# A two-layer graph attention kernel: the pair chain and the flags one row block forward, and gathers that wait for no row block

**Profile.** One profiled execution on the slowest core, in us unless ns is written; L12 is line 12 of the kernel. 1 busy time (PEld: TensorE's weight loads), 2 busy tenths in 40 slices (PEclk: granted clock), 3 DMA queues, 4 the chain that ended last, 5 costly groups with the idle time before them and its releaser, 6 DMA issues.

```text
span 404.3 us, 5203 instructions
## 1 busy us (share of the span) xinstructions
PE 347.5 (86%) x1648; PEld 213.5 (53%) x1648; DVE 321.9 (80%) x813; ACT 199.5 (49%) x449; POOL 189.6 (47%) x178
## 2 busy tenths in 40 slices
PE   0899999999997987999999973588988999999970
PEld 0444645555443433788686842465545665665540
DVE  2999999967718886767878577679899999999771
ACT  3966864666230122555554431013444676677780
POOL 7777567777742000000000027788778778880000
PEclk9999999999999999899999985899999999999996
DMA  7999455437992023911211126666665666662013
GB/s 255 376 379 383 144 197 170 142 106 179 271 202 78 23 82 100 369 55 55 81 54 56 54 80 195 182 167 178 169 184 163 189 196 217 198 196 99 26 55 138
DMA packets 34757, 65.10 MB, mean 161 GB/s; under 512 B 15648, under 2 KB 16800, under 8 KB 32672
## 3 DMA queue, kind: packets, MB, share of 16 engines
q1 hardware_dynamic: 25632, 42.45, 31.4%
q0 software_dynamic: 9088, 22.20, 19.7%
HBM read 53.50 MB, written 8.52 MB: 153 GB/s over the span
## 4 chain that ended last, share of the span: by engine, by line
PE 38%; DVE 37%; POOL 8%; issue 5%; ACT 5%; DMA 4%; SPq 0%; DVEq 0%; ACTq 0%
PE ps L636 19%; PE ps L826 13%; POOL adjT L604 8%; DVE adjT L1979 8%; DMA arenaA<-in_x_dram 2%; DVE arenaC L1846 2%; DVE adjT L1844 2%; DVE ps L1904 2%; DVE ps L1897 2%; DVE arenaA L1910 2%; DVE arenaB L1302 2%; DVE stage L1969 2%; PE ps L618 2%; PE ps L815 2%; DVE arenaA L1314 1%
## 5 line engine op out<-in xcount | busy, mean ns | idle before, releaser
L636 PE MATMUL ps<-arenaB,adjT 128*128 128x512 f16 x512 | 116.0, 383 | 1.8 <-ACT adjT L999 0.8
L527 POOL DMA_INDIRECT pr<-in_adj_dram,aidx x79 | 82.8, 1048 | 29.8 <-issue 23.0
L604 POOL DMA_INDIRECT adjT<-seqtab,eidx x64 | 78.5, 1227 | 19.5 <-issue 19.5
L940 PE MATMUL ps<-adjT,stage 128*128 128x264 f32 x256 | 67.2, 410 | 19.8 <-DVE adjT L1979 12.0
L636 PEld LDWEIGHTS ps<-arenaB,adjT 128*128 128x128 f16 x512 | 49.5, 99 | 60.2 <-issue 3.8
L604 POOL DMA_INDIRECT adjT<-seqtab,near x16 | 21.5, 1341 | 115.6 <-DMA seqtab<-arenaA 110.9
L940 PEld LDWEIGHTS ps<-adjT,stage 128*128 128x128 f32 x256 | 49.2, 199 | 42.2 <-DVE ps L1904 23.2
L826 PE MATMUL ps<-stage 128*128 128x272 f32 x256 | 61.6, 394 | 0.0
L853 PE MATMUL ps<-adjT 128*128 128x512 f32 x120 | 54.1, 593 | 1.0 <-ACT ps L1119 1.0
L826 PEld LDWEIGHTS ps<-stage 128*128 128x128 f32 x256 | 47.8, 191 | 9.4 <-issue 0.3
L1979 DVE TENSOR_TENSOR adjT<-adjT 128x1024 f32<-128x1024 f32 (+2 forms) x35 | 47.9, 1372 | 1.9 <-ACT adjT L1215 1.9
(11 more groups left out here) (275 smaller groups left out, 488.2 us busy)
## 6 DMA issues: line engine op xcount, KB each, us to landing
stage<-in_adj_dram SPq DMA_DIRECT2D x16, 1024.0 KB, 6.1
seqtab<-arenaA SPq DMA_DIRECT2D x16, 264.0 KB, 2.0
arenaA<-in_x_dram SPq DMA_DIRECT2D x4, 1024.0 KB, 13.2
out_dram<-arenaC SPq DMA_DIRECT2D x16, 256.0 KB, 3.5
arenaB<-in_x_dram SPq DMA_DIRECT2D x1, 1536.0 KB, 10.7
pr<-in_adj_dram,aidx POOLq DMA_INDIRECT x79
arenaC<-in_L_gnn_Wq_dram SPq DMA_DIRECT2D x1, 1024.0 KB, 16.5
arenaC<-in_L_gnn_Wk_dram SPq DMA_DIRECT2D x1, 1024.0 KB, 19.8
```

The lines of the kernel that those rows point to most:

```text
L527: g.indirect_dma_start(out=avals[:, t:t + 1], out_offset=None, in_=adj_flat, in_offset=bass.IndirectOffsetOnAxis(ap=aidx[:, t:t + 1], axis ...
L604: g.indirect_dma_start(out=Grow[:, b % GR, k, :], out_offset=None, in_=seqtab, in_offset=bass.IndirectOffsetOnAxis(ap=source, axis=0)).the ...
L636: ins = t.matmul(bank(4 + b % 2), adjT[:, b, j, :], xsplit[:, w, j, :], start=(j == 0 and w == 0), stop=(j == NB - 1 and w == 1))
L940: ins = t.matmul(bank(2 * (b % 2) + c, HALF), ehot[:, b % 2, k - 1, :], Grow[:, b % GR, k, c * HALF:(c + 1) * HALF], start=False, stop=(k ...
```

**Starting point.**

- time, median of 3 runs: 403.57 us (401.91 to 403.63)
- time of the profiled execution: 406.12 us
- its span: 404.3 us
- PE (TensorE matmul) busy: 347.5 us, 86%
- DVE (VectorE) busy: 321.9 us, 80%
- ACT (ScalarE) busy: 199.5 us, 49%
- POOL (GpSimd) busy: 189.6 us, 47%
- L636, the products of the row blocks: 116.0 us
- L527, the gathers of `adj` at the pairs: 82.8 us, 29.8 us idle before them

**Task.**

```python
def _L0_gnn_ref(inst_feature, aggregator_matrix, rel_pair_index, Wq, bq, Wk, bk):
    sub, obj = rel_pair_index[:, 0], rel_pair_index[:, 1]      # 10000 pairs
    q = (inst_feature[sub] @ Wq.T + bq).reshape(-1, HEADS, DK)  # 8 heads of 64
    k = (inst_feature[obj] @ Wk.T + bk).reshape(-1, HEADS, DK)
    att = ((q * k).sum(-1) / np.sqrt(DK)).T.astype(inst_feature.dtype)
    scores = jnp.zeros((HEADS, n, n), dtype=inst_feature.dtype)
    scores = scores.at[:, sub, obj].set(att)
    scores = jnp.where(mask[None], -jnp.inf, scores)            # mask: adj is 0
    scores = scores.at[:, di, di].set(1e-07)
    attn = jax.nn.softmax(scores, axis=2)
    return (attn.sum(axis=0) / HEADS) @ inst_feature
...
def _L1_gnn_ref(x, adj, W_seq, a1, a2, W_out, b_out):
    seq = (x @ W_seq).reshape(N, H, DH)                         # 16 heads of 32
    scores = score1[:, :, None] + score2[:, None, :]            # seq . a1, seq . a2
    scores = leaky_relu(scores) + (1.0 - adj)[None, :, :] * MASK_VAL
    hidden = einsum('hij,jhd->ihd', softmax(scores), seq).reshape(N, D_IN)
    return elu(hidden @ W_out + b_out)
x = _layernorm(x + _L0_gnn_ref(x, adj, ...))
x = _layernorm(x + _L1_gnn_ref(x, adj, ...))
```

**Patch.** The gathers of a group wait for the landing of the group two back only, and no longer for a finished row block. VectorE lists row block 14 before `count_pairs`, and row block 15 before `match_pairs`. On TensorE the pieces of the pair chain move about one block forward. On the path with few pairs `pe_sum_flags` stands after step 6 of the last block, and `raise_flag` behind the first row sum.

```diff
--- before.py
+++ after.py
@@ -522,8 +522,6 @@
                 group = t // GROUP
                 if t % GROUP == 0 and group >= 2:
                     pool.wait_ge(c_av[group % 2], 16 * GROUP * (group // 2))
-                if t % GROUP == 0 and group >= 3:
-                    pool.wait_ge(ax_made, group - 1)
                 g.indirect_dma_start(out=avals[:, t:t + 1], out_offset=None, in_=adj_flat,
                                      in_offset=bass.IndirectOffsetOnAxis(ap=aidx[:, t:t + 1], axis=0)
                                      ).then_inc(c_av[group % 2], 16)
@@ -715,7 +713,7 @@
                     multiply(b, q * Q, (q + 1) * Q)
                     if q == 3 and b == 0:
                         turn_rows(2)
-            for b in range(2, NB - 2):
+            for b in range(2, 13):
                 if b == 3:
                     for k in range(4):
                         turn_weights(2 * k, 2 * k + 2)
@@ -724,28 +722,26 @@
                     multiply(b, 0, 2 * Q)
                 if 2 < b and b + 1 < SENT:
                     turn_rows(b + 1)
-                if b == 13:
-                    pair_offsets()
                 multiply(b, 2 * Q, 3 * Q)
                 if b == 2:
                     turn_rows(3)
-                if b == 13:
-                    pair_list()
+                if b == 12:
+                    pair_offsets()
                 multiply(b, 3 * Q, NB)
-            multiply(NB - 2, 0, Q)
+            pair_list()
+            multiply(13, 0, 14)
             pair_places()
             pair_turn()
-            multiply(NB - 2, Q, Q + 2)
+            multiply(13, 14, NB)
             pair_qk()
-            multiply(NB - 2, Q + 2, 12)
+            multiply(14, 0, 6)
             pair_rows()
-            multiply(NB - 2, 12, NB)
+            multiply(14, 6, 12)
             count_rows()
-            multiply(NB - 1, 0, 2)
             pair_sums()
-            multiply(NB - 1, 2, 6)
+            multiply(14, 12, NB)
             pair_scatter()
-            multiply(NB - 1, 6, 11)
+            multiply(NB - 1, 0, 6)
             def loop_a(u):
                 D_, M_, S_ = A_dve, A_pe, A_act
                 for c in range(NCH):
@@ -962,12 +958,13 @@
             with pe.If(count < FEWER + 1):
                 pe.wait_ge(fast_done, 1)
                 correct(0)
-                multiply(NB - 1, 11, NB)
+                multiply(NB - 1, 6, 7)
                 pe_sum_flags()
+                multiply(NB - 1, 7, NB)
                 pe_first_norm()
                 pe_second_layer()
             with pe.If(FEWER < count):
-                multiply(NB - 1, 11, NB)
+                multiply(NB - 1, 6, NB)
                 pe_sum_flags()
                 pe_many_pairs(count)
                 pe.wait_ge(pairs_ready, 1)
@@ -1512,12 +1509,12 @@
                         dve.wait_ge(c_a12, 32)
                     score_weights(b - 4)
             listing(NB - 3)
+            listing(NB - 2)
             count_pairs()
             place_pairs()
             fetch_pairs()
-            listing(NB - 2)
+            listing(NB - 1)
             match_pairs()
-            listing(NB - 1)
 
             def last_rows():
                 all_listed()
@@ -1768,8 +1765,6 @@
             def rest(fast):
 
                 v.tensor_copy(Wx[:, :, :, D // 2:HC], Wa[:]).then_inc(pairs_ready, 1)
-                if fast:
-                    raise_flag()
 
                 def sum_rows(b):
                     dve.wait_ge(corr_made, b + 1)
@@ -1821,6 +1816,8 @@
                     v.tensor_copy(erow[:, c * 4 * KE:(c + 1) * 4 * KE], sp_[:, :, 17]).then_inc(edges_made, 1)
 
                 sum_rows(0)
+                if fast:
+                    raise_flag()
                 norm_rows(0)
                 sum_rows(1)
                 v.tensor_scalar(near[:], ek[:, :, 0], -1.0, 0.0, ALU.add, ALU.max)
```

**Effect.** The kernel now needs 1.5% less time.

The changed kernel takes 397.61 us (median of 10, 396.20 to 398.37) against 403.60 us for the kernel before (median of 10). The ratio is 0.9852, with a 95% interval of 0.983 to 0.9875, so about 6.0 us are gone. The profiled execution of the changed kernel took 398.89 us, with a span of 397.1 us.

A forecast was written before the change was run, and what follows sets the result against it. The prediction took TensorE to bound the kernel. It summed 4.3 us of pair-chain stalls and 1.9 us from the flag to 6.2 us saved, giving 397.4 us, range 395.6 to 400.2.

The forecast's parts named there:

- The count of the pairs: On VectorE: after the listing of row block 14 (5.3 us), the pair chain starts near 114.5 us, 5.0 us earlier.
- the slack I had counted on: On VectorE: last gather lands near 113.7 us, ahead of the pair chain's start near 114.5 us.
- The chain's term: TensorE up to row block 15's end: 4.3 of 5.3 us of pair-chain stalls back, about 1 us of small new ones.
- The flag term: Behind row block 15: first row sum no longer waits for its end; stalls shrink 1.5 to 2 us, 1.9 in the sum.
- The way to the slower side: Gathers land as late as before; TensorE stands 5.8 us at offsets and listing; 404.3 us; slower by over 0.5%: 0.04.
- Behind that point: The work that follows is bound by TensorE, then by gathers and VectorE, and shifts as a whole.

**Why the prediction was right.**

The forecast was 397.4 us (395.6 to 400.2) and faster; measured were 397.61 us, 1.5% faster (ratio 0.9852, 0.983 to 0.9875).

The main cause: TensorE stands far less for the pair chain (1.31 us instead of 5.02 us up to the end of row block 15) and for the norm of row block 0 (0.31 us instead of 2.18 us behind it), so that layer two starts 6.6 us earlier (157.26 us instead of 163.87 us). Two nearly separate gains make this up; in runs of one session, the gathers and the chain's places together, without the flag, took 3.9 us off (404.17 to 400.32 us), and the flag alone 2.9 us (401.25 us).

| from the traces | before | after | gain |
|---|---|---|---|
| row block 15 ends (chain and gathers) | 156.73 us | 153.38 us | 3.35 us |
| from there to layer two (flag) | 7.14 us | 3.88 us | 3.26 us |

- **The gathers pay only together with the chain's new places.** I argued that taking the gathers' two waits for a row block (2.05 and 4.39 us) away lets the chain move forward. That holds, and neither half does it alone. With the waits taken away alone the kernel took 404.00 us against 404.17 us: TensorE reaches the offsets, its first piece of the chain, at 122.3 us in its own order, and VectorE stands 5.65 us for it. With everything but the waits' removal it took 405.47 us: TensorE reaches the offsets at 117 us and stands 4.35 us there. The stall of 2.75 us for the fetched rows is gone in that kernel too, and the diagonal's is 0.37 us; they were only exchanged for the one at the offsets. With both halves they go and nothing comes in their place.
- **The count of the pairs was to start near 114.5 us; it started at 114.91 us.** Two steps behind this were wrong, and they partly cancelled, by luck. I took the landing behind the last gather to be as long as before (2.4 us) and the last gather to be made 5.8 us earlier, and so put the landing at 113.7 us. With the gathers' waits taken away alone, the last gather is made by 109.79 us, 7.3 us earlier, and the count follows at 114.66 us, 4.87 us later. So the gathers gained 1.5 us more than forecast (all 79 took 81.2 us instead of 82.8 us), and the landing gave 2.5 us back. In the changed kernel the listing of block 14 ends at 114.8 us, so almost nothing was left of the slack I had counted on.
- **The chain's term was too large.** I expected 4.3 of 5.3 us of stalls back; the gain by the end of row block 15 is 3.35 us. Of the 5.3 us, 0.25 us stood behind row block 15, at the flag, so 5.02 us could be won before its end, and 1.31 us of small stalls are left (0.16 + 0.36 + 0.61 + 0.18). The flag's product, which now lies inside the block, takes 0.14 us more, and the changed kernel's profile comes to this stretch 0.17 us later. The largest remaining stall, 0.61 us at L690, was not in my sum: the change takes out the four products that stood between the row count and the sums of the pairs. VectorE waits 1.07 us for the row count, and TensorE then waits for VectorE. The forecast also did not agree with itself: 4.3 us off 156.73 us is 152.4 us, and I wrote that block 15 ends near 153 us (it ended at 153.38 us).
- **The flag term had the right mechanism and size.** I said that the row sum of block 0 no longer waits for the end of block 15, worth 1.5 to 2 us, and that the fillers may run at the full clock. From block 15 to layer two 3.26 us were gained: the stalls there shrank by 1.87 us (2.18 to 0.31 us), the six fillers, from the start of the first to the start of layer two, by 1.00 us (2.56 to 1.56 us), and the rest is small. With all but the flag the kernel took 400.32 us, and with the flag alone 401.25 us against 404.17 us.
- **That the total came so close is partly luck.** The chain gave 0.95 us less than its term (3.35 against 4.3 us), and the part behind row block 15 gave 1.36 us more (3.26 against 1.9 us), 1.00 us of it from the clock, for which the point forecast held no term. The sum in the traces is 6.6 us, the medians have 6.0 us, and the forecast was 6.2 us.
- **Why the flag was expensive.** Before, VectorE worked through its orders one by one, with the copy of the flag ahead of the first row sum, and the flag's product stood behind row block 15. The row sum needs neither. With the flag put back, VectorE stands 4.40 us before it, and then all of block 0's norm (sum, statistics, root, scale) lies open between block 15 and layer two.
- **The way to the slower side** that I named is what the kernel with the gathers' waits kept shows: gathers landing late make the advanced chain stop TensorE. I priced the standing at 5.8 us; 4.35 us of standing and about 2 us of slower clock behind it (0.50; eight products took 3.57 us instead of 1.89 us) made 6.23 us in all. I set this against the chain's 5.3 us only and left out the flag, whose gain that kernel also has. By its rows layer two starts at 163.49 us, as early as before (163.87 us); the time was 405.47 us (ratio 1.0031, 0.9997 to 1.0065) against the 404.3 us I named, and what it is above the rows is not explained.
- **Behind that point** little changed, as I said: from the start of layer two to the end the profiled executions have 240.4 us before and 239.8 us after.

**What to carry to other kernels.**

When a side chain is threaded through a busy engine's program, moving its inputs earlier and moving its places earlier are one change. Here the inputs alone gained nothing, the places without the inputs cost 4.2 us over the flag moved alone, and both together gained 3.9 us. Look also for an operation on an in-order engine that waits for something which the work behind it does not need (here the copy of a flag, 2.9 us alone), and put it behind that work. When a stall of a few us on TensorE is priced, a slower clock behind it belongs in the range: it came behind one of 4.35 us, and behind one of 2.75 us in one profile and not in another.

**What the runs showed of the hardware.**

- **The last gather landed later behind its making when it was made earlier.** It took 2.4 us from the end of its making to the count before the change, and 4.9 us with the gathers' waits taken away alone. In the first stretch the DMA share was 0.85, in the second 1.39 (the view's share can exceed 1). The stretch of the kernel before, and that of the kernel with the waits taken away alone:

```profile
117.10:119.50 2.40, 2.40 (x13) 1.08 (x11) 0.00 (x0) 0.58 (x1) 0.25 (x3) 1.00 0.85 186
```

```profile
109.80:114.60 4.80, 4.80 (x24) 2.19 (x23) 0.00 (x0) 0.58 (x1) 0.20 (x2) 1.00 1.39 162
```

  The second holds a lull. The packets of all DMA queues in the kernel with the waits taken away alone, from 111.0 to 112.2 us, from 112.2 to 113.6 us and from 113.6 to 114.6 us:

```profile
DMA packets 1191, 0.29 MB, mean 244 GB/s; under 512 B 1190, under 2 KB 1190, under 8 KB 1190
...
DMA packets 42, 0.01 MB, mean 7 GB/s; under 512 B 42, under 2 KB 42, under 8 KB 42
...
DMA packets 845, 0.22 MB, mean 216 GB/s; under 512 B 845, under 2 KB 845, under 8 KB 845
```

  The kernel before has the lull too (46 packets from 112.8 to 113.8 us), but its last gather was made at 117.1 us, behind it. So 1.4 of the 2.5 us more may be the lull; what makes it is not shown. Transposing transfers of the row blocks are on their way in both stretches (from 116.59 us for 3.20 us before, from 104.96 us for 8.97 us with the waits taken away), so that they are there does not tell the two apart. The Trainium skill, "Perfetto Trace Analysis", section "DMA Instruction — SWDGE (GPSIMD)", says that the end which a profile shows for such a transfer is the end of the making of its descriptors, not of the data's movement. Both kernels agree: the count starts 2.4 and 4.9 us behind that end.
- **The clock's two levels show in the products of 512 columns.** Fillers started 0.22 us apart at the granted clock of 1.00 (four in 0.87 us, changed kernel) and 0.43 us apart at 0.50 (six in 2.56 us, kernel before):

```profile
161.30:163.87 2.57, 2.57 (x7) 1.09 (x6) 2.10 (x8) 1.39 (x3) 0.00 (x0) 0.50 1.00 371
```

  The Trainium skill, "TensorE: Matmul & The Clock Gate", section "Wait — 56ns, not 53.3ns?", gives 215.7 and 426.7 ns from start to start; the traces agree.
- **The same stall was followed by either level.** TensorE stood 2.75 us for the fetched rows in the kernel before and with the flag moved alone, behind the same work. The granted clock behind it was 1.00 in the first and 0.50 in the second (131.20 to 133.00 us), where turning these rows took 1.97 us instead of 1.09 us. In the kernel before, the clock fell later, after TensorE had stood for 1.69 us and twice for about 0.25 us, beside turns and corrections of little work; in the kernel with the gathers' waits kept it fell at a stall of 4.35 us. The stretch behind the stall in the kernel before:

```profile
131.40:134.40 3.00, 2.95 (x15) 1.89 (x16) 2.79 (x15) 1.56 (x3) 0.00 (x0) 1.00 0.00 0
```
